# Probabilities by context in a split-float attention: three matmuls of 256 columns a tile into one accumulator, evicted once

## The diff under test

Each context tile now takes three matmuls of 256 columns (high by high, high by low, low by high), all accumulated into the same 256 columns of PSUM. ScalarE scales that sum once into `o_sb`, which now has two buffers by the step's parity; `o_lo`, its semaphore and VectorE's scale-and-add are gone.

```diff
-    o_lo = sb("o_lo", [P, D])
-    o_sb = sb("o_sb", [P, D])
+    o_sb = sb("o_sb", [P, 2, D])
...
-            def o_scale_lo(g, par):
+            def o_scale(g, par):
                 act.wait_ge(av_filled, g + 1)
                 act.wait_ge(rinv_ready, g + 1)
-                act.wait_ge(o_ready, g)
-                act.activation(o_lo[:], ps[:, ACC, D:2 * D], ACT.Copy, scale=rinv[:, par:par + 1]
-                               ).then_inc(olo_ready, 1)
+                act.activation(o_sb[:, par, :], ps[:, ACC, 0:D], ACT.Copy, scale=rinv[:, par:par + 1]
+                               ).then_inc(o_ready, 1)
...
-            def o_finish(g, par):
-                dve.wait_ge(rinv_ready, g + 1)
-                dve.wait_ge(olo_ready, g + 1)
-                dve.scalar_tensor_tensor(out=o_sb[:], in0=ps[:, ACC, 0:D], scalar=rinv[:, par:par + 1], in1=o_lo[:],
-                                         op0=ALU.mult, op1=ALU.add).then_inc(o_ready, 1)
-
...
-                if before:
-                    o_finish(g - 1, (t + 1) % 2)
...
-            def o_transposes(g):
+            def o_transposes(g, par):
                 pe.wait_ge(o_ready, g + 1)
                 for k in range(KD):
-                    ins = pe.transpose(ps[:, MISC, k * P:(k + 1) * P], o_sb[:, k * P:(k + 1) * P], ident[:])
+                    ins = pe.transpose(ps[:, MISC, k * P:(k + 1) * P], o_sb[:, par, k * P:(k + 1) * P], ident[:])
                 ins.then_inc(ot_filled, 1)
...
-                    pe.matmul(ps[:, ACC, :], probsT[0:r, 0, j, :],
-                              ctxs[0:r, b % 2, j, :, :].rearrange("p a d -> p (a d)"), start=(j == 0), stop=False)
-                    ins = pe.matmul(ps[:, ACC, 0:D], probsT[0:r, 1, j, :], ctxs[0:r, b % 2, j, 0, :],
-                                    start=False, stop=(j == NJ - 1))
+                    for a, s in ((0, 0), (0, 1), (1, 0)):
+                        ins = pe.matmul(ps[:, ACC, 0:D], probsT[0:r, a, j, :], ctxs[0:r, b % 2, j, s, :],
+                                        start=(j + a + s == 0), stop=(j == NJ - 1 and a == 1))
```

More of the change, by code:

```diff
@@ L188, in perceiver_layer @@
             sem("scores_filled"), sem("row_max"), sem("neg_max"), sem("exp_done"), sem("sum_done"), sem("rinv_ready"))
-        av_filled, olo_ready, o_ready = sem("av_filled"), sem("olo_ready"), sem("o_ready")
+        av_filled, o_ready = sem("av_filled"), sem("o_ready")
         ot_filled, ot_copied, vp_filled, vp_low, vp_high = (
@@ L507, in step @@
                 if before:
-                    o_scale_lo(g - 1, (t + 1) % 2)
+                    o_scale(g - 1, (t + 1) % 2)
                 if spread:
@@ L551, in wts @@
                     wt_split_hi(n)
-            o_scale_lo(G - 1, (NT - 1) % 2)
+            o_scale(G - 1, (NT - 1) % 2)
             heads_split_hi(0)
@@ L807, in _ @@
             batches(dve, step)
-            o_finish(G - 1, (NT - 1) % 2)
             def wt_split_lo(n):
@@ L1109, in step @@
                         pe.wait_ge(qp_ready, g + 2 if after else g + 1)
-                        o_transposes(g - 1)
+                        o_transposes(g - 1, (t + 1) % 2)
                     if spread:
@@ L1191, in _ @@
             pe.wait_ge(vp_high, G - 1)
-            o_transposes(G - 1)
+            o_transposes(G - 1, (NT - 1) % 2)
             attention_weights(3)
```

## The computation

```python
# x: (8, 64, 256), ctx: (8, 1601, 256), all float32; 16 heads of 64
def xattn(Q, K, V, WQ, WK, WV, WO, bO):
    q = (Q @ WQ).reshape(N, ql, 16, 64)
    k = (K @ WK).reshape(N, kl, 16, 64)
    v = (V @ WV).reshape(N, kl, 16, 64)
    weights = softmax(einsum('nqhk,nlhk->nhql', q, k) / sqrt(64), axis=3)
    attn = einsum('nhqk,nkhv->nqhv', weights, v).reshape(N, ql, 16 * 64)
    return attn @ WO + bO

x = x + xattn(layernorm(x), ctx, ctx, ...)      # the part that the change touches
x = x + self_attention(layernorm(x), ...)       # over the 64 rows, softmax over the queries' axis
x = x + swiglu_ffn(layernorm(x), ...)           # 768 hidden columns
```

## The kernel as it stood

| | us |
|---|---|
| median of three runs | 921.55 |
| span of the profiled execution | 918.6 |
| TensorE matmul busy | 899.7 (98%) |
| VectorE busy | 526.5 (57%) |
| ScalarE busy | 441.3 (48%) |
| GpSimd busy | 126.3 (14%) |

### Profiler output for the unedited kernel

One profiled execution on the slowest core, in us unless ns is written; L12 is line 12 of the kernel. 1 busy time (PEld: TensorE's weight loads), 2 busy tenths in 40 slices (PEclk: granted clock), 3 DMA queues, 4 the chain that ended last, 5 costly groups with the idle time before them and its releaser, 6 DMA issues.

```text
span 918.6 us, 16003 instructions
## 1 busy us (share of the span) xinstructions
PE 899.7 (98%) x5978; PEld 842.7 (92%) x5978; DVE 526.5 (57%) x1068; ACT 441.3 (48%) x999; POOL 126.3 (14%) x51
## 2 busy tenths in 40 slices
PE   6999999999999999999999999999999999999988
PEld 5899999999999999999999999999999998888988
DVE  7655555555555555565556555655555555778885
ACT  5544544444444544454445444544454444555552
POOL 6600030002100130004000400040000002380000
PEclk9999999999999999999999999999999999999999
DMA  7100020002000100010002000100004001130000
GB/s 243 74 1 1 1 72 1 1 1 73 0 0 0 71 0 0 0 71 0 0 0 71 0 0 0 39 32 0 0 0 138 1 1 47 58 116 1 2 1 24
DMA packets 14193, 26.17 MB, mean 28 GB/s; under 512 B 2760, under 2 KB 12240, under 8 KB 13136
## 3 DMA queue, kind: packets, MB, share of 16 engines
q1 hardware_dynamic: 11504, 25.18, 7.9%
q10 hardware_dynamic: 2656, 0.53, 0.3%
HBM read 25.18 MB, written 0.52 MB: 28 GB/s over the span
## 4 chain that ended last, share of the span: by engine, by line
PE 93%; DVE 5%; ACT 1%; issue 1%; DMA 0%; DVEq 0%
PE ps L1046 31%; PE ps L1139 21%; PE ps L1141 11%; PE ps L1031 10%; PE ps L966 7%; PE ps L1037 3%; PE ps L1061 3%; PE ps L1021 2%; PE ps L1054 2%; PE ps L1263 1%; PE ps L1341 1%; DVE heads L881 1%; PE ps L1277 1%; DVE xn L657 1%; DVE fp L813 1%
## 5 line engine op out<-in xcount | busy, mean ns | idle before, releaser
L1046 PE MATMUL ps<-ctxT,qp 128*128 128x400 f32 (+1 forms) x1536 | 334.0, 358 | 0.2
L1139 PE MATMUL ps<-ctxs,probsT 128*128 (+2 forms) x832 | 309.5, 409 | 0.0
L1046 PEld LDWEIGHTS ps<-ctxT,qp 128*128 128x128 f32 x1536 | 264.2, 189 | 4.8 <-DVE ctxT L699 1.9
L1141 PE MATMUL ps<-ctxs,probsT 128*128 (+2 forms) x832 | 231.9, 279 | 0.0
L706 DVE TENSOR_TENSOR probsT<-ps,probsT 128x512 fp32r<-128x512 f32 (+1 forms) x256 | 150.2, 588 | 126.6 <-ACT probsT L456 125.5
L1139 PEld LDWEIGHTS ps<-ctxs,probsT 128*128 128x128 f32 (+1 forms) x832 | 156.6, 188 | 29.3
L456 ACT ACTIVATE probsT<-ps 128x512 fp32r<-128x512 f32 (+1 forms) x256 | 132.0, 516 | 86.9 <-PE ps L1031 86.1
L1141 PEld LDWEIGHTS ps<-ctxs,probsT 128*128 128x128 f32 (+1 forms) x832 | 157.3, 189 | 0.0
L1031 PE MATMUL ps<-ident,probs 128*128 128x128 f32 (+1 forms) x832 | 132.8, 273 | 2.2 <-issue 1.2
L1031 PEld LDWEIGHTS ps<-ident,probs 128*128 128x128 f32 (+1 forms) x832 | 102.1, 140 | 11.9 <-issue 1.8
L466 ACT ACTIVATE probs<-ps,negmax 128x1200 f32<-128x1200 f32 x64 | 80.8, 1262 | 61.1 <-DVE negmax L727 61.1
(11 more groups left out here) (101 smaller groups left out, 936.4 us busy)
## 6 DMA issues: line engine op xcount, KB each, us to landing
raw<-in_ctx_dram SPq DMA_DIRECT2D x8, 1536.0 KB
WKs<-in_L_xattn_WK_dram SPq DMA_DIRECT2D x4, 256.0 KB, 5.1
WQs<-in_L_xattn_WQ_dram SPq DMA_DIRECT2D x4, 256.0 KB, 6.1
WVs<-in_L_xattn_WV_dram SPq DMA_DIRECT2D x1, 1024.0 KB, 11.9
nat<-in_L_attn_q_w_dram SPq DMA_DIRECT2D x1, 1024.0 KB, 5.4
nat<-in_L_attn_k_w_dram SPq DMA_DIRECT2D x1, 1024.0 KB, 8.0
nat<-in_L_attn_v_w_dram SPq DMA_DIRECT2D x1, 1024.0 KB, 10.3
WOs<-in_L_xattn_WO_dram SPq DMA_DIRECT2D x1, 1024.0 KB, 5.1
```

Of the source, the lines that this page charges most:

```text
L1046: ins = pe.matmul(ps[:, SC + n, 0:w], qp[:, a, k, :], ctxT[:, c, k, n * CW:n * CW + w], start=(r == 0), stop=(r == len(order) - 1))
L1139: pe.matmul(ps[:, ACC, :], probsT[0:r, 0, j, :], ctxs[0:r, b % 2, j, :, :].rearrange("p a d -> p (a d)"), start=(j == 0), stop=False)
L1141: ins = pe.matmul(ps[:, ACC, 0:D], probsT[0:r, 1, j, :], ctxs[0:r, b % 2, j, 0, :], start=False, stop=(j == NJ - 1))
```

## On the chip

Change in run time: +0.75%.

The kernel after takes 928.04 us (median of four runs, 927.41 to 929.19), the kernel before in the same comparison 921.35 us (919.49 to 922.68). The ratio is 1.0075, with a 95% interval of 1.0062 to 1.0088: slower by 6.7 us, inside the range and on the side that was forecast.

The account below looks back on a forecast made before the run. TensorE's issue of matmuls was taken as the bound: 832 tiles, each about 0.013 us longer, make 10.8 us, taken as 9 us because some tiles before were slower. It expected 930.5 us, range 924 to 935 us.

Parts of the forecast that it names:

- the side that was forecast: Whole kernel: slower by over 0.3%, given a chance of 0.81; within 0.3% had 0.12, faster by over 0.3% had 0.07.
- The sum: Context tiles on TensorE: each about 0.013 us longer, 10.8 us over 832 tiles, taken as 9 us.
- The 0.12 us: Price of one 256-column matmul, read from the feed-forward stage before; three make 0.36 us a tile against 0.347 us.
- The allowance: Context tiles: some before are a little slower than the seven measured, so 9 us was taken instead of 10.8 us.
- VectorE's 31.0 us of scale-and-add: Eviction: VectorE loses 64 operations of 484 ns, 31.0 us, claimed not to lie on TensorE's path.
- The feared way to 918 us: Rival: freed VectorE time shortens hidden waits for probabilities while three matmuls issue as closely; about 918 us, faster-side chance 0.07.
- The last step: End of the context stage: `o_sb` ready sooner with nothing following to cover it, may return some tenths of a microsecond.

## Review

### Why the prediction was right, and where a term missed

The main cause is the third matmul of each context tile (up to 128 of the 1,601 context rows). TensorE is the bound (98% busy, 0.0 us idle before these matmuls), and with the same 768 columns a tile takes longer in three matmuls of 256 columns than in one of 512 and one of 256. The stage runs in 64 steps, one for each batch and pair of heads, with 13 tiles each; five of the eight steps of a batch are alike and called ordinary here. In an ordinary step before, the starts lie 232 ns apart after a 512-column matmul and 117 ns after the 256-column one, 349 ns a tile; after the change 3 x 120 = 360 ns. Cutting the 512-column matmul in two for 12 of 13 tiles, with PSUM halves and evictions left as they were, gave 928.12 us against 921.0 us, a loss of 7.1 us where the whole change lost 6.7 us (921.35 to 928.04 us).

**The sum.** The prediction priced the new form at 0.12 us a matmul from the feed-forward stage of the trace before, which made 10.8 us, and took 9 us because some tiles before were slower. The 0.12 us held. The trace shows 9.0 us more at the end of the last tile; 0.7 of them arise before the first multiplication by WV, beyond what the first step's tiles account for, and what caused them is not shown. So 8.3 us belong to the tiles. An ordinary step of 13 tiles grew by 0.16 us, 0.0123 us a tile, which would be 10.2 us for 832 tiles. The allowance was needed: the step with context transposes among its tiles grew by 0.06 us only, the two behind it by 0.07 and 0.04 us. But its size was a guess, as no row gave the number of slower tiles or their pace, so that 9 came close to 8.3 us is in part luck. The Trainium skill, page "TensorE: Matmul & The Clock Gate", section "Back-to-back issue gap", gives the isolated gap between matmuls as columns over 2.4 GHz plus about 2.5 ns, and says that in a stream of pairs of weight load and matmul both set the spacing; as an estimate from that page, the fixed part alone of a third matmul would add 832 x 2.5 ns = 2.1 us. For the pairs of this kernel the trace shows a larger added part, near 12 ns in an ordinary step, and the measurement decides.

**Columns or weight load.** That columns and a fixed part, and not the weight load, make the distance was assumed. With 240 columns instead of 256 in 2,432 of 2,496 matmuls, the other 16 left out, the starts moved from 120 to 112 ns, and the kernel took 912.74 us instead of 928.04 us, so the weight load is not what sets the 120 ns. Which half of the pair, load or matmul, carries the fixed part stays open, since every matmul here comes with its own load.

**What was said to be off the path.** VectorE's 31.0 us of scale-and-add were said to bring nothing. With ScalarE's single eviction of the first PSUM half and the old matmuls, the second half being left out of the result, the kernel took 921.01 us against 921.0 us (ratio 0.9995, 0.9984 to 1.0006), with VectorE at 496.1 us instead of 526.5. The feared way to 918 us, freed VectorE time shortening hidden waits, had no room: from 200 us to the end of the last tile the profile lists 1.4 us of waits of TensorE with the old eviction, and the same 1.4 us with the new one.

**The term that missed.** The last step, "where nothing follows to cover" the eviction, was to return some tenths of a microsecond. It returned 0.06 us: from the end of the last tile to the end of the span lie 132.81 us with the split alone (old eviction) and 132.75 us in the kernel after. Something does follow the last tile and covers the eviction, 12 transposes of weights. These rows of the chain that ended last show them and the transposes of `o_sb` behind them, first with the split alone, then in the kernel after:

```profile
792.57 1.31 PE ps L1161 x12
793.88 0.36 PE ps L1054 x2
```

```profile
793.50 1.31 PE ps L1148 x12
794.81 0.23 PE ps L1043 x2
```

The transposes of `o_sb` come 1.31 us after the last tile in both, and 0.13 us is all that the new eviction gains there.

**The size.** The median moved by 6.7 us, not 9. The profiled execution of the kernel before had a brief fall of TensorE's granted clock behind the stage that the change touches; the other executions show only their mean clock, so where theirs fell is not shown. In a later comparison three runs of the kernel before had a mean clock of 1.000 and took 919.33, 919.37 and 919.74 us; the ten others, at 0.996 or 0.998, took 920.66 to 922.99 us. Three of the four runs after are at 1.000, with 927.41, 927.66 and 928.42 us. Between the middle ones lie 927.66 - 919.37 = 8.3 us, as many as belong to the tiles. That the 1.6 us between these 8.3 us and the 6.7 us of the medians come from how often the clock fell fits the runs but is not shown, as the clock of the four runs behind the 921.35 us is not known. Nor is it shown that the change itself makes the fall rarer: the split alone had a mean clock below 1.000 in two of four runs, the new eviction alone in six of ten.

### What to carry to other kernels

On a path bound by the issue of matmuls, count matmuls as well as columns: here one matmul more per 768 columns cost 11 to 12 ns in ordinary steps, and 832 of them some 8 us. A wide matmul that serves two products with one weight load was worth an extra eviction here, where the evicting engine is off the path. A price for a new form is best read from the same form elsewhere in the same trace, over many in a row, since single starts are printed to 10 ns and the whole loss was 11 to 12 ns a tile.

### What the runs showed of the hardware that was not expected

The pair of 512 and 256 columns is not equally fast everywhere. In the step with context transposes the median distance after a 512-column matmul was 240 ns, in the step behind it 241, in ordinary steps 232; the 256-column matmuls of the kernel after had 120 ns in all of them. What slows the wide one there was not tried.

The mean granted clock is below 1.000 in some executions of the same kernel (10 of 13 of the kernel before) and not in others. TensorE sat idle 2.45 us for VectorE just before the stretch where it fell, in the profiled executions before and after alike, and only the one before fell. These rows of the two timelines show what it costs, first before, then after:

```profile
884.16 4.26 PE L966 MATMUL ps<-wp,heads 128*128 128x256 f32 x24 [2.45 <-DVE heads L881]
```

```profile
893.05 3.13 PE L955 MATMUL ps<-wp,heads 128*128 128x256 f32 x24 [2.45 <-DVE heads L870]
```

The same 24 matmuls take 4.26 us with the fall and 3.13 us without.
